# z of tiles 6 to 13 as three fp32r products of split operands, with raw weights kept in late rows of t_sb

## The chip, the cores and the metric

The kernel runs on the 8 cores of one Trainium2 chip, one image of the batch on each core. The metric is device microseconds of the slowest core. Nothing is exchanged between the cores.

## The reference, cut to what matters

```python
# x: (8, 256, 80, 80) f32, one image per core
h = (x - mean) * (gamma * rsqrt(var + eps)) + beta         # per channel
X = rfft2(h); h = irfft2(X * (alpha_real + 1j*alpha_imag)) # per channel
res2 = h
t = conv1x1(h, pi_w, pi_b)                                 # 256 -> 256
y = gelu(dwconv3(t, dw_w, dw_b))                           # 3x3, per channel
y = conv1x1(y, fpw_w, fpw_b)
y = gelu(conv1x1(y, ffn1_w, ffn1_b))                       # 256 -> 512
y = conv1x1(y, ffn2_w, ffn2_b)                             # 512 -> 256
h = conv1x1(y, po_w, po_b) + res2
out = conv1x1(h, post_w, post_b) + x
```

Since alpha is one number for a channel, the real part is a scaling of h, and the imaginary part is a fixed transform along W, the same for every row of the image: a Toeplitz matrix that takes even columns to odd ones and odd to even ones. The kernel calls its result z, and res2 = affine(x) + gain_z * z.

## The kernel before, in words

**Weights.** The products of fpw and ffn1 (w1), and of ffn2, po and post (w2), are multiplied out on the chip at the start, so that after the gelu of the 3x3 there are two matrices left: w1 (256 to 512) and w2 (512 to 256), beside pi and post. Each of the four is split into a high part in fp32r and the rest, also in fp32r (`_h`, `_l`), and so is every moving operand. One product is then three fp32r matmuls, high by high, low by high and high by low (PASSES, in `products`, lines 313 to 320).

**Tiles.** The image is cut by rows: TILE_ROWS is 4, twelve times 6, and 4, so 14 tiles, of 480 pixels (the first and last 320). 256 channels are two chunks of 128 partitions (KC = 2).

**Stages of a tile on TensorE.**
- `z_stage(t)`, lines 326 to 341: x comes a second time, already transposed, as `xw_sb` (120 partitions: 3 rows of 40 columns; 4 blocks of 256 channels: 2 groups of 3 rows by even and odd). For each of 2 channel chunks, 2 groups and 2 parities one f32 matmul with the 120x128 block of xw_sb as weights and 120 columns of `toep_sb` moving. 8 calls a tile; in tiles 0 and 13 there are 2 rows to a group, so 80 columns. The result lies in `z_ps`.
- `t1_stage`: pi times res (res_h, res_l, the split res2), 12 matmuls into `t_ps`.
- `w1_stage`: w1 times g1 (g_h, g_l, the split gelu of the 3x3), 24 matmuls into `f_ps`, four chunks through two banks.
- `post_stage` and `w2_stage`: post times res and w2 times g2 (the split second gelu) into the same `out_ps`, 12 and 24 matmuls. w2 goes by halves of g2: q = 0 and q = 1.

**Order.** The orders are written out by hand, one list for each engine, and the waits are on semaphores. From n = 6 on TensorE does t1(n - 1), z(n), w1(n - 4), post(n - 4), w2(n - 4).

**ScalarE.** `affine` (line 508, x_sb in place), `res_high` (517), `take_t1` (530 and 532: t_ps into the padded image `t1_sb`, called t_sb in the profile, and into acc_sb), `gelu1` (542) and its copy to g1_h (545), `gelu2` (558) and its copy to g2_h (562). In step n: take_t1(n - 1), gelu2(n - 4, 0), gelu2(n - 4, 1), res_high(n), affine(n + 1), gelu1(n - 3).

**VectorE.** `res2` (691: adds z to x_sb), `res_low` (697), `taps` (724: eight of the nine taps of the 3x3, in place in acc_sb; the tiles 2 to 11 go in pairs, called units, four taps in an even step and four in an odd one), `split_g1` (731), `split_g2` (738), `add_out` (749). In an even step split_g1(n - 4) comes first; in an odd tile it is already done at the end of the even step before it. `take_t1` of a tile waits for a split_g1, because acc_sb has two buffers.

**GpSimd** only sets zeros at the start: the warm-up operand and the pads of t1_sb (lines 832 to 834). **SP** issues all DMAs; xw_sb and x_sb have three slots each, and a slot of xw_sb is free when z of its tile is done.

**Start.** Raw weights arrive in `r_pi`, `raw1` (in g2_sb), `raw2`; `r_p` holds first the zeros of the warm-up, then the product of po and post. `make_b_out` (line 395, one-column f32 matmuls that give a bias) is the last reader of raw2 and r_p on TensorE. The prologue, up to n = 5, has an order of its own, in which tile 2 is the first pair's first half: taps(2, ...) there is unit 2, tiles 2 and 3.

Of the kernel before, what the change touches and what calls it, by code (L numbers as in the profile page):

```python
# [21 lines left out]
C, H, W = 256, 80, 80  # L22
E2 = 2 * C
# [23 lines left out]
TAPS = [(0, -1), (0, 1), (-1, -1), (-1, 0), (-1, 1), (1, -1), (1, 0), (1, 1)]  # L47
CONV_STEPS = KC * len(TAPS)
PASSES = [(0, 0), (1, 0), (0, 1)]
EPS = 1e-5  # L50
BN_STEPS = 4 + KC + 1 + 2 * 3 + 4

# [42 lines left out]
def conv_block_program(nc, x, xw, vec, toep, raw_pi, raw_w1, raw_w2, out):  # L95
# [11 lines left out]
    with ctx:  # L107
# [8 lines left out]
        post_hl = [sb(f"post_{s}", [128, KC, C], f32r) for s in "hl"]  # L116
        w1_hl = [sb(f"w1_{s}", [128, KC, E2], f32r) for s in "hl"]
        w2_hl = [sb(f"w2_{s}", [128, KE, C], f32r) for s in "hl"]
        r_pi = sb("r_pi", [128, KC, C])
        raw2 = sb("raw2", [128, raw_w2.shape[1]])  # L120
        r_p = sb("r_p", [128, KC, C])
        toep_sb = sb("toep_sb", [GROUP * HW, 2, GROUP * HW])
        vecs = sb("vecs", [128, NVEC])
        bn = sb("bn", [128, 11, KC])
# [7 lines left out]
                at += k * n  # L132
            return found

        r_post, r_po, r_ffn2 = views(raw2, [(KC, C), (KC, C), (KC, E2)])


        xw_sb = sb("xw_sb", [GROUP * HW, XW_SLOTS, GROUPS * 2, C])
        x_sb = sb("x_sb", [128, X_SLOTS, KC, NPX])
# [1 line left out]
        res_h = sb("res_h", [128, RES_SLOTS, KC, NPX], f32r)  # L141
        res_l = sb("res_l", [128, RES_SLOTS, KC, NPX], f32r)
        t1_sb = sb("t1_sb", [128, KC, H + 2, W + 2])
        acc_sb = sb("acc_sb", [128, 2, KC, PAIR_PX])
        g1_h = sb("g1_h", [128, KC, NPX], f32r)
        g1_l = sb("g1_l", [128, KC, NPX], f32r)
# [1 line left out]
        g2_h = sb("g2_h", [128, KE, NPX], f32r)  # L148
        g2_l = sb("g2_l", [128, KE, NPX], f32r)

        raw1 = g2_sb[:, :, :].rearrange("p k n -> p (k n)")[:, 0:raw_w1.shape[1]]
        r_fpw, r_ffn1 = views(raw1, [(KC, C), (KC, E2)])
        zeros = r_p[:, :, :].rearrange("p k n -> p (k n)")
# [27 lines left out]
        pi_split, post_split = sem("pi_split"), sem("post_split")  # L181
        w1_split, w2_split = sem("w1_split"), sem("w2_split")
        z_done = sem("z_done")
        affine_done = sem("affine_done")
        res2_done = sem("res2_done")
        res_h_done = sem("res_h_done")
# [45 lines left out]
        @block.sync  # L232
        def _(sp):
            def load_xw(t):
                if exists(t):
                    wait_for(sp, z_done, t - XW_SLOTS, KC, KC)
                    part = TILE_ROWS[t] // GROUPS * HW
                    sp.dma_start(xw_sb[0:part, t % XW_SLOTS, :, :], xw[0, t, 0:part]) \
                        .then_inc(xw_loaded[t % XW_SLOTS], 16)

            def load_x(t):
                if exists(t):
                    wait_for(sp, res_l_done, t - X_SLOTS, 1, 1)
                    sp.dma_start(x_sb[:, t % X_SLOTS, :, 0:npx(t)], rows_of(x, t)) \
                        .then_inc(x_loaded[t % X_SLOTS], 16)

            def load_xres(t):
                if exists(t):
                    wait_slot(sp, out_stored, t - 2)
                    sp.dma_start(xres_sb[:, t % 2, :, 0:npx(t)], rows_of(x, t)).then_inc(xres_loaded[t % 2], 16)  # L250

            def store(o, first, stop):
                wait_for(sp, out_added, o, KC, stop)
                sp.dma_start(rows_of(out, o)[:, slice(first, stop)], xres_sb[:, o % 2, slice(first, stop), 0:npx(o)]) \
                    .then_inc(out_stored[o % 2], 16)
            def load_vec():
                sp.dma_start(vecs[:, :], vec).then_inc(vecs_loaded, 16)

            def load_toep():
                sp.dma_start(toep_sb[:, :, :], toep).then_inc(toep_loaded, 16)  # L260

            def load_pi():
                sp.dma_start(r_pi[:, :, :].rearrange("p k n -> p (k n)"), raw_pi).then_inc(pi_loaded, 16)

            def load_raw1():
                sp.dma_start(raw1, raw_w1).then_inc(raw1_loaded, 16)

            def load_raw2():
                sp.dma_start(raw2[:, :], raw_w2).then_inc(raw2_loaded, 16)

            load_toep()
            load_pi()
            load_xw(0)
            load_vec()
            load_raw1()
            load_x(0)
            load_x(1)
            load_xw(1)
            load_xw(2)
            load_x(2)  # L280
            load_x(3)
            load_raw2()
            load_xw(3)
            load_x(4)
            load_xres(0)
            load_xw(4)
            load_xw(5)
            load_xw(6)
            load_xw(7)
            load_xres(1)  # L290
            load_x(5)
            load_x(6)
            load_x(7)
            for n in range(5, TILES + LAST_LAG):
                if n > 5:
                    load_xw(n + 2)
                    load_x(n + 2)
                o = n - LAST_LAG
                if o < TILES - 1:
                    store(o, 0, KC)  # L300
                else:
                    for k in range(KC):
                        store(o, k, k + 1)
                load_xres(o + 2)
            wait_slot(sp, out_stored, TILES - 2)
            sp.wait_ge(out_stored[(TILES - 1) % 2], 16 * ((TILES - 1) // 2 + KC))
# [3 lines left out]
        def _(pe):  # L310
# [15 lines left out]
            def z_stage(t, first=0, stop=KC):  # L326
                if not exists(t):
                    return
                if t == 0:
                    pe.wait_ge(toep_loaded, 16)  # L330
                wait_slot(pe, xw_loaded, t)
                rows = TILE_ROWS[t] // GROUPS
                for c in range(first, stop):
                    wait_for(pe, res2_done, t - 1, KC, 1 + c)
                    z = z_ps[c][:, 0:npx(t)].rearrange("p (e n) -> p e n", e=2)
                    for g in range(GROUPS):
                        for e in range(2):
                            last = mm(z[:, 1 - e, g * rows * HW:(g + 1) * rows * HW],  # L338
                                      xw_sb[0:rows * HW, t % XW_SLOTS, 2 * g + e, c * 128:(c + 1) * 128],
                                      toep_sb[0:rows * HW, e, 0:rows * HW], start=True, stop=True)  # L340
                    last.then_inc(z_done, 1)
# [149 lines left out]
        def _(act):  # L491
# [29 lines left out]
            def take_t1(t):  # L521
                if not exists(t):
                    return
                if t == 0:
                    act.wait_ge(pads_zeroed, 2)
                wait_for(act, g1_l_done, 2 * (t // 2) - 3, 1, 1)
                for k in range(KC):
                    wait_for(act, t1_ready, t, KC, 1 + k)
                    src = t1_ps[k][:, 0:npx(t)]
                    activation(t1_rows([t], k), image_rows(src), ACT.Identity,  # L530
                               bias=v("pi_b", k)).then_inc(t1_taken, 1)
                    activation(acc([t], k), src, ACT.Identity, bias=bn_col(centre_b, k),  # L532
                               scale=tap_w(0, 0, k)).then_inc(t1_taken, 1)
# [42 lines left out]
            def copy_w2(b):  # L576
                act.wait_ge(w2_made, b + 1)
                activation(flat(w2_hl[0])[:, b * 512:(b + 1) * 512], out_ps2[:, b, :], ACT.Copy) \
                    .then_inc(w2_copied, 1)
            bn_root()  # L580
            affine(0)
            copy_w1(0)
# [25 lines left out]
            gelu2(1, 0)  # L608
            gelu2(1, 1)
            take_t1(4)  # L610
            gelu1(2)
            for n in range(6, TILES + LAST_LAG):
                t, s, g, u = n, n - 1, n - FF_LAG + 1, n - FF_LAG
                take_t1(s)
                gelu2(u, 0)
                gelu2(u, 1)
                res_high(t)
                affine(t + 1)
                gelu1(g)

# [2 lines left out]
        def _(dve):  # L623
# [130 lines left out]
            def take_b_out():  # L754
                take_bias(b_out, KC, b_out_ps, VEC["post_b"], b_out_made, b_out_taken)

            dve.wait_ge(vecs_loaded, 16)
            bn_program()
            split_pi()
# [34 lines left out]
            split_g2(1, 0)  # L794
            taps(2, 4, 6)
            split_g2(1, 1)
            taps(2, 6, 8)
            for n in range(6, TILES + LAST_LAG):
                t, u, o = n, n - FF_LAG, n - LAST_LAG
# [16 lines left out]
                if exists(t):  # L816
                    res_low(t)
                    taps(unit, late, end)
                    if not opens_pair(u + 1):
                        split_g1(u + 1)  # L820
                else:
                    if not opens_pair(u + 1):
                        split_g1(u + 1)
                    taps(unit, late, max(late, end - 2))
                    add_out(u)
                    split_g2(u + 1, 0)
                    taps(unit, max(late, end - 2), end)


        @block.gpsimd  # L830
        def _(pool):
            nc.gpsimd.memset(zeros, 0.0).then_inc(zeros_set, 1)
            nc.gpsimd.memset(t1_sb[:, :, 1:H + 1, 0:W + 2:W + 1], 0.0).then_inc(pads_zeroed, 1)
            nc.gpsimd.memset(t1_sb[:, :, 0:H + 2:H + 1, :], 0.0).then_inc(pads_zeroed, 1)


# [56 lines left out]
```

## Time and profile before

| | |
|---|---|
| median of 3 runs | 269.65 us (268.52 to 285.29) |
| the profiled execution's own time | 269.56 us |
| its span on the slowest core (core 4) | 267.8 us |
| spans of the eight cores | 264.5 to 267.8 us |
| mean granted TensorE clock of core 4 | 0.987 |
| TensorE, weight loads, VectorE, ScalarE busy | 96%, 84%, 84%, 60% |

The span runs from the first to the last instruction of a core. TensorE's busy time is that of matmuls, which overlap; weight loads run beside them. Names of tiles in the profile leave out numbers: z_ps for z_ps0 and z_ps1, t_sb for t1_sb, g_h for g1_h and g2_h, f_ps for f1_ps.

### The profile page before, as it was taken

The page shows a single profiled execution, that of the slowest core. Times are in us where ns is not written, and L with a number is a line of the kernel's source. Part 1 is how long each engine was busy: PE and PEld are TensorE (multiplying, and loading weights), DVE is VectorE, ACT ScalarE, POOL GpSimd, SP SyncE. Part 2 cuts the span into 40 slices and gives each one's busy share as a digit, 9 for nine tenths or more (in the row PEclk, how much of TensorE's full clock was granted, in tenths as well). Part 3 has the DMA queues.
Part 4 walks back from the last instruction along what each step waited for, and adds up shares of the span by engine and source line. Part 5 has one row for each costly group of instructions (what it writes and reads, how often), then busy time and mean ns, then how long its engine had stood idle before and what let it go on. Part 6 is the DMA issues. An engine that isn't in the chain of part 4 may idle for free.

```text
span 267.8 us, 3512 instructions; the slowest of 8 cores (264.5 to 267.8 us)
## 1 busy us (share of the span) xinstructions
PE 256.6 (96%) x1310; PEld 225.2 (84%) x1310; DVE 225.4 (84%) x282; ACT 161.0 (60%) x234; POOL 1.5 (1%) x7
## 2 busy tenths in 40 slices
PE   8769997999999999999999999999999999999995
PEld 6458897897888888888988988889888888888895
DVE  0558999999979999789997899988899958899632
ACT  1376885838267567657485693756937376364550
POOL 2000000000000000000000000000000000000000
PEclk9979999799999999999999999999999999999999
DMA  6998947221625425254252332301204022040311
GB/s 142 244 236 252 235 110 222 76 72 50 155 68 183 113 75 146 73 181 108 81 147 76 106 99 71 119 0 73 73 2 148 0 76 73 5 142 2 122 75 49
DMA packets 13979, 28.67 MB, mean 107 GB/s; under 512 B 1107, under 2 KB 11979, under 8 KB 13835
## 3 DMA queue, kind: packets, MB, share of 16 engines
q1 hardware_dynamic: 13963, 28.45, 37.3%
q8 instruction: 10, 0.16, 0.3%
q14 instruction: 6, 0.05, 0.1%
HBM read 21.90 MB, written 6.55 MB: 106 GB/s over the span
## 4 chain that ended last, share of the span: by engine, by line
PE 91%; DMA 4%; issue 2%; ACT 1%; SPq 1%; DVE 1%; ACTq 0%
PE out_ps L318 39%; PE f_ps L318 26%; PE t_ps L318 14%; PE z_ps L338 9%; DMA x_sb<-in_x 4%; PE out_ps L445 1%; PE f_ps L435 1%; PE f_ps L427 1%; PE out_ps L395 1%; ACT x_sb L508 0%; DVE res_l L697 0%; ACT res_h L517 0%; ACT g_sb L558 0%; DVE x_sb L691 0%; DVE xres_sb L749 0%
## 5 line engine op out<-in xcount | busy, mean ns | idle before, releaser
L724 DVE SCALAR_TENSOR_TENSOR acc_sb<-t_sb,vecs,acc_sb 128x960 f32<-128x960 f32 (+2 forms) x144 | 129.0, 951 | 2.5 <-ACT acc_sb L532 2.5
L558 ACT ACTIVATE g_sb<-f_ps,b 128x480 f32<-128x480 f32 (+1 forms) x56 | 35.6, 639 | 38.3 <-PE f_ps L318 38.1
L318 PE MATMUL f_ps<-g_h,w_h 128*128 128x480 f32 (+1 forms) x112 | 42.4, 378 | 0.8 <-ACT g_sb L558 0.4
L318 PE MATMUL f_ps<-g_h,w_l 128*128 128x480 f32 (+1 forms) x112 | 41.4, 369 | 0.0
L318 PE MATMUL out_ps<-g_l,w_h 128*128 128x480 f32 (+1 forms) x112 | 41.4, 369 | 0.0
L318 PE MATMUL out_ps<-g_h,w_l 128*128 128x480 f32 (+1 forms) x112 | 41.3, 369 | 0.0
L318 PE MATMUL f_ps<-g_l,w_h 128*128 128x480 f32 (+1 forms) x112 | 41.3, 369 | 0.0
L318 PE MATMUL out_ps<-g_h,w_h 128*128 128x480 f32 (+1 forms) x112 | 41.1, 367 | 0.0
L738 DVE TENSOR_TENSOR g_l<-g_sb,g_h 128x960 fp32r<-128x960 f32 (+1 forms) x28 | 30.8, 1104 | 10.6 <-ACT g_h L562 10.6
L530 ACT ACTIVATE t_sb<-t_ps,vecs 128x480 f32<-128x480 f32 (+1 forms) x28 | 18.0, 643 | 20.6 <-DVE g_l L731 17.6
L542 ACT ACTIVATE acc_sb<-acc_sb 128x480 f32<-128x480 f32 (+1 forms) x28 | 15.7, 581 | 22.8 <-DVE acc_sb L724 22.7
L338 PEld LDWEIGHTS z_ps<-toep_sb,xw_sb 120*128 120x128 f32 (+1 forms) x224 | 27.5, 193 | 0.7
L562 ACT ACTIVATE g_h<-g_sb 128x960 fp32r<-128x960 f32 (+1 forms) x28 | 27.2, 970 | 0.9
L338 PE MATMUL z_ps<-toep_sb,xw_sb 120*128 120x120 f32 (+1 forms) x224 | 27.5, 275 | 0.0
L318 PE MATMUL t_ps<-res_h,pi_h 128*128 128x480 f32 (+1 forms) x56 | 22.2, 397 | 4.6 <-DVE res_l L697 2.4
L318 PEld LDWEIGHTS f_ps<-g_h,w_h 128*128 128x128 f32 x112 | 21.0, 188 | 4.3 <-ACT g_sb L558 0.8
L731 DVE TENSOR_TENSOR g_l<-acc_sb,g_h 128x960 fp32r<-128x960 f32 (+1 forms) x14 | 15.5, 1106 | 10.3 <-ACT g_h L545 10.3
L318 PEld LDWEIGHTS out_ps<-g_h,w_h 128*128 128x128 f32 x112 | 21.0, 188 | 2.9
L318 PEld LDWEIGHTS out_ps<-g_h,w_l 128*128 128x128 f32 x112 | 21.0, 188 | 2.8
L318 PEld LDWEIGHTS f_ps<-g_l,w_h 128*128 128x128 f32 x112 | 21.0, 188 | 2.7
L318 PEld LDWEIGHTS out_ps<-g_l,w_h 128*128 128x128 f32 x112 | 21.0, 188 | 2.7
L318 PEld LDWEIGHTS f_ps<-g_h,w_l 128*128 128x128 f32 x112 | 21.0, 188 | 2.5
(67 smaller groups left out, 340.0 us busy)
## 6 DMA issues: line engine op xcount, KB each, us to landing
x_sb<-in_x SPq DMA_DIRECT2D x12, 480.0 KB, 4.6
xw_sb<-in_xw SPq DMA_DIRECT2D x12, 480.0 KB, 6.4
xres_sb<-in_x SPq DMA_DIRECT2D x12, 480.0 KB, 3.9
out<-xres_sb SPq DMA_DIRECT2D x12, 480.0 KB, 3.0
raw<-in_raw_w SPq DMA_DIRECT2D x1, 1024.0 KB, 9.8
g_sb<-in_raw_w SPq DMA_DIRECT2D x1, 768.0 KB, 7.6
xw_sb<-in_xw SPq DMA_DIRECT2D x2, 320.0 KB, 4.8
x_sb<-in_x SPq DMA_DIRECT2D x2, 320.0 KB, 6.3
```

Source lines behind the costliest of these rows:

```text
L318: ins = mm(dst, stat[i][a], mov[i][b], start=(first and i == 0 and p == 0), stop=(last and i == n - 1 and p == len(PASSES) - 1))
L338: last = mm(z[:, 1 - e, g * rows * HW:(g + 1) * rows * HW], xw_sb[0:rows * HW, t % XW_SLOTS, 2 * g + e, c * 128:(c + 1) * 128], toep_sb[0: ...
L395: last = mm(b_out_ps[:, 2 * o:2 * o + 1], w[:, q, o * 128:(o + 1) * 128], v(b, q), start=(i == 0 and q == 0), stop=(i == 1 and q == KC - 1))
L427: last = mm(b1_ps[:, 2 * o:2 * o + 1], r_ffn1[:, q, o * 128:(o + 1) * 128], v("fpw_b", q), start=(q == 0), stop=(q == KC - 1))
L435: last = mm(p_ps[:, k * C:(k + 1) * C], r_po[:, q, k * 128:(k + 1) * 128], r_post[:, q, :], start=(q == 0), stop=(q == KC - 1))
L530: activation(t1_rows([t], k), image_rows(src), ACT.Identity, bias=v("pi_b", k)).then_inc(t1_taken, 1)
L542: activation(g, g, ACT.Gelu).then_inc(gelu1_done, 1)
L558: activation(g2_sb[:, c, 0:npx(t)], f1_ps[c % 2][:, 0:npx(t)], ACT.Gelu, bias=b1[:, c:c + 1]).then_inc(gelu2_done, 1)
L562: activation(g2_h[:, two, 0:npx(t)], g2_sb[:, two, 0:npx(t)], ACT.Copy).then_inc(g2_h_done, 1)
L724: stt(a, t1_rows(tiles, k, dh, dw), tap_w(dh, dw, k), a, ALU.mult, ALU.add) \
L731: tt(g1_l[:, :, 0:npx(t)], acc([t]), g1_h[:, :, 0:npx(t)].bitcast(f32), ALU.subtract).then_inc(g1_l_done, 1)
L738: tt(g2_l[:, two, 0:npx(t)], g2_sb[:, two, 0:npx(t)], g2_h[:, two, 0:npx(t)].bitcast(f32), ALU.subtract).then_inc(g2_l_done, 1)
```

## The change

From tile 6 on (FIRST_SPLIT_Z) z is made of three fp32r matmuls for each f32 one: the transposed tile xw_sb and toep_sb are each split into high and low fp32r parts (xw_h, xw_l, toep_h, toep_l). ScalarE makes the high part (`toep_high`, `xw_high`), VectorE the low one (`toep_low`, `xw_low`), once for the Toeplitz and once a tile for x, one tile ahead of z. xw_h and xw_l have one buffer each, so the split of tile t waits for z of tile t - 1.

The room for the four new tensors comes from r_pi, raw2 and r_p, which are now views of rows 41 and on of t1_sb (the rows of tiles 7 and on, FIRST_LATE). The pads of those rows are zeroed by GpSimd only after the last reader of the raw weights, and take_t1(7) waits for that.

```diff
+FIRST_LATE = 7
+FIRST_SPLIT_Z = 6
...
-        r_pi = sb("r_pi", [128, KC, C])
-        raw2 = sb("raw2", [128, raw_w2.shape[1]])
-        r_p = sb("r_p", [128, KC, C])
+        toep_hl = [sb(f"toep_{s}", [GROUP * HW, 2, GROUP * HW], f32r) for s in "hl"]
...
+        late_rows = [t1_sb[:, k, 1 + TILE_AT[FIRST_LATE]:, :].rearrange("p r w -> p (r w)") for k in range(KC)]
+        raw2 = late_rows[0][:, 0:raw_w2.shape[1]]
+        r_post, r_po, r_ffn2 = views(raw2, [(KC, C), (KC, C), (KC, E2)])
+        r_p, r_pi = views(late_rows[1][:, 0:2 * KC * C], [(KC, C), (KC, C)])
...
+        xw_h = sb("xw_h", [GROUP * HW, GROUPS * 2, C], f32r)
+        xw_l = sb("xw_l", [GROUP * HW, GROUPS * 2, C], f32r)
...
             def z_stage(t, first=0, stop=KC):
...
                 wait_slot(pe, xw_loaded, t)
+                if t >= FIRST_SPLIT_Z:
+                    pe.wait_ge(toep_split, 2)
+                    pe.wait_ge(xw_h_done, t - FIRST_SPLIT_Z + 1)
+                    pe.wait_ge(xw_l_done, t - FIRST_SPLIT_Z + 1)
...
                         for e in range(2):
+                            if t >= FIRST_SPLIT_Z:
+                                x_hl = [m[0:rows * HW, 2 * g + e, c * 128:(c + 1) * 128] for m in (xw_h, xw_l)]
+                                last = products(z[:, 1 - e, g * rows * HW:(g + 1) * rows * HW], [x_hl],
+                                                [[m[0:rows * HW, e, 0:rows * HW] for m in toep_hl]], True, True)
+                                continue
...
             def take_t1(t):
...
+                if t == FIRST_LATE:
+                    act.wait_ge(pads_zeroed, 4)
...
+            def toep_high():
+                activation(toep_hl[0][:, :, :], toep_sb[:, :, :], ACT.Copy).then_inc(toep_split, 1)
+
+            def xw_high(t):
+                if not exists(t):
+                    return
+                wait_slot(act, xw_loaded, t)
+                if t > FIRST_SPLIT_Z:
+                    wait_for(act, z_done, t - 1, KC, KC)
+                p = TILE_ROWS[t] // GROUPS * HW
+                activation(xw_h[0:p], xw_sb[0:p, t % XW_SLOTS, :, :], ACT.Copy).then_inc(xw_h_done, 1)
...
             take_t1(4)
+            toep_high()
+            xw_high(6)
             gelu1(2)
             for n in range(6, TILES + LAST_LAG):
...
                 res_high(t)
+                xw_high(t + 1)
                 affine(t + 1)
                 gelu1(g)
...
+            def toep_low():
+                dve.wait_ge(toep_split, 1)
+                tt(toep_hl[1][:, :, :], toep_sb[:, :, :], toep_hl[0][:, :, :].bitcast(f32), ALU.subtract) \
+                    .then_inc(toep_split, 1)
+
+            def xw_low(t):
+                if exists(t):
+                    dve.wait_ge(xw_h_done, t - FIRST_SPLIT_Z + 1)
+                    p = TILE_ROWS[t] // GROUPS * HW
+                    if t > FIRST_SPLIT_Z:
+                        wait_for(dve, z_done, t - 1, KC, KC)
+                    tt(xw_l[0:p], xw_sb[0:p, t % XW_SLOTS, :, :], xw_h[0:p].bitcast(f32), ALU.subtract) \
+                        .then_inc(xw_l_done, 1)
...
             taps(2, 4, 6)
             split_g2(1, 1)
+            toep_low()
+            xw_low(6)
             taps(2, 6, 8)
             for n in range(6, TILES + LAST_LAG):
...
                     res_low(t)
                     taps(unit, late, end)
+                    xw_low(t + 1)
                     if not opens_pair(u + 1):
                         split_g1(u + 1)
...
         def _(pool):
             nc.gpsimd.memset(zeros, 0.0).then_inc(zeros_set, 1)
-            nc.gpsimd.memset(t1_sb[:, :, 1:H + 1, 0:W + 2:W + 1], 0.0).then_inc(pads_zeroed, 1)
-            nc.gpsimd.memset(t1_sb[:, :, 0:H + 2:H + 1, :], 0.0).then_inc(pads_zeroed, 1)
+            late = 1 + TILE_AT[FIRST_LATE]
+            nc.gpsimd.memset(t1_sb[:, :, 1:late, 0:W + 2:W + 1], 0.0).then_inc(pads_zeroed, 1)
+            nc.gpsimd.memset(t1_sb[:, :, 0:1, :], 0.0).then_inc(pads_zeroed, 1)
+            pool.wait_ge(w2_made, 2)
+            pool.wait_ge(b_out_made, 1)
+            pool.wait_ge(pi_split, 2)
+            pool.wait_ge(post_split, 2)
+            nc.gpsimd.memset(t1_sb[:, :, late:H + 1, 0:W + 2:W + 1], 0.0).then_inc(pads_zeroed, 1)
+            nc.gpsimd.memset(t1_sb[:, :, H + 1:H + 2, :], 0.0).then_inc(pads_zeroed, 1)
```

## Rows read from the trace of the kernel before

**Rows 1.** The page's head: span, then busy us, share, instructions.

```profile
span 267.8 us, 3512 instructions; the slowest of 8 cores (264.5 to 267.8 us)
PE 256.6 (96%) x1310; PEld 225.2 (84%) x1310; DVE 225.4 (84%) x282; ACT 161.0 (60%) x234; POOL 1.5 (1%) x7
```

**Rows 2.** The chain that ended last, in order: start us, us, what.

```profile
34.62 3.46 PE out_ps L445 x16
...
43.54 1.68 PE out_ps L395 x16
...
46.96 4.41 PE t_ps L318 x12
...
74.78 2.62 PE t_ps L318 x12
77.39 1.78 PE z_ps L338 x16
...
79.18 5.45 PE f_ps L318 x24
...
129.93 1.78 PE z_ps L338 x16
...
136.92 7.81 PE out_ps L318 x36
...
199.63 1.75 PE z_ps L338 x16
...
214.44 1.75 PE t_ps L318 x12
216.19 0.37 issue
```

**Rows 3.** Stretches: busy us of each engine, granted clock, DMA share, GB/s.

```profile
46.96:51.37 4.41, 4.41 (x14) 3.69 (x15) 4.41 (x8) 3.68 (x6) 0.00 (x0) 0.61 0.41 115
...
114.66:149.52 34.86, 34.86 (x178) 30.60 (x177) 31.84 (x33) 22.80 (x32) 0.00 (x0) 1.00 0.40 114
```

**Rows 4.** Groups by form, TensorE: busy us, mean ns, idle before.

```profile
L338 PE MATMUL z_ps<-toep_sb,xw_sb 120*128 120x120 f32 x192 | 23.7, 276 | 0.0
...
L338 PE MATMUL z_ps<-toep_sb,xw_sb 80*128 80x80 f32 x32 | 3.8, 272 | 0.0
```

**Rows 5.** Timeline of weight loads after z(13): start us, us, what.

```profile
201.15 0.19 PEld L318 LDWEIGHTS f_ps<-g_h,w_h 128*128 128x128 f32 x1
201.26 0.19 PEld L318 LDWEIGHTS f_ps<-g_h,w_l 128*128 128x128 f32 x1
```

**Rows 6.** Groups by form, ScalarE.

```profile
L562 ACT ACTIVATE g_h<-g_sb 128x960 fp32r<-128x960 f32 x24 | 24.2, 1008 | 0.8
```

**Rows 7.** Timeline of ScalarE, steps 6, 9 and 9: [idle before, releaser].

```profile
75.12 0.61 ACT L542 ACTIVATE acc_sb<-acc_sb 128x480 f32<-128x480 f32 x1 [6.68 <-DVE acc_sb L724]
...
129.84 0.66 ACT L530 ACTIVATE t_sb<-t_ps,vecs 128x480 f32<-128x480 f32 x1 [4.32 <-DVE g_l L731]
...
143.46 0.61 ACT L542 ACTIVATE acc_sb<-acc_sb 128x480 f32<-128x480 f32 x1 [2.54 <-DVE acc_sb L724]
```

**Rows 8.** Timeline of VectorE, before step 6 and in steps 8 to 10.

```profile
71.62 4.59 DVE L724 SCALAR_TENSOR_TENSOR acc_sb<-t_sb,vecs,acc_sb 128x960 f32<-128x960 f32 x4
77.92 1.16 DVE L731 TENSOR_TENSOR g_l<-acc_sb,g_h 128x960 fp32r<-128x960 f32 x1 [1.71 <-ACT g_h L545]
...
118.67 1.16 DVE L738 TENSOR_TENSOR g_l<-g_sb,g_h 128x960 fp32r<-128x960 f32 x1 [1.30 <-ACT g_h L562]
...
128.66 1.15 DVE L731 TENSOR_TENSOR g_l<-acc_sb,g_h 128x960 fp32r<-128x960 f32 x1
...
140.07 1.15 DVE L738 TENSOR_TENSOR g_l<-g_sb,g_h 128x960 fp32r<-128x960 f32 x1
141.14 1.15 DVE L697 TENSOR_TENSOR res_l<-x_sb,res_h 128x960 fp32r<-128x960 f32 x1
...
146.26 1.16 DVE L731 TENSOR_TENSOR g_l<-acc_sb,g_h 128x960 fp32r<-128x960 f32 x1 [1.71 <-ACT g_h L545]
```

More of the change, by code:

```diff
@@ L133, in views @@
             return found
-        r_post, r_po, r_ffn2 = views(raw2, [(KC, C), (KC, C), (KC, E2)])
         xw_sb = sb("xw_sb", [GROUP * HW, XW_SLOTS, GROUPS * 2, C])
@@ L183, in conv_block_program @@
         z_done = sem("z_done")
+        toep_split = sem("toep_split")
+        xw_h_done, xw_l_done = sem("xw_h_done"), sem("xw_l_done")
         affine_done = sem("affine_done")
@@ L268, in load_raw2 @@
             def load_raw2():
-                sp.dma_start(raw2[:, :], raw_w2).then_inc(raw2_loaded, 16)
+                sp.dma_start(raw2, raw_w2).then_inc(raw2_loaded, 16)
             load_toep()
```

## The prediction

> **What bounds the kernel now.** The page comes first: of a span of 267.8 us TensorE is busy 256.6, VectorE 225.4 and ScalarE 161.0 [rows 1]. Busy is not bound, so the chain of waits comes next, in order of time. From tile 6 on it stays on TensorE: t1 of one tile 2.62 us, z of the next 1.78, w1 5.21, post and w2 together 7.81, and again, 17.43 us a tile, each piece starting where the last one ends [rows 2]. The reader is to see that nothing lies between the pieces. So whatever z gains or loses on TensorE from tile 6 on is gained or lost in the span, unless another engine then comes late. The stretch of two tiles from 114.66 to 149.52 says how late they may come: VectorE is busy 31.84 of 34.86 us and ScalarE 22.80 [rows 3]. VectorE is the one to watch.
>
> The profiled execution took 269.56 us, 1.8 over its span and 0.1 from the median of 269.65, so sums made against it need no correction.
>
> **z on TensorE.** z of a tile is 8 calls in f32, and each is recorded as two instructions: 16 a tile, 224 in all [rows 4]. 16 in 1.78 us is 111 ns each. The changed z has 8 times three products, 24 instructions with 24 weight loads, on the same 120 columns.
>
> What sets the 111 ns? If it were the columns, fp32r would win. The fp32r products of t1 take 2.62/12 = 218 ns for 480 columns and 1.75/12 = 146 ns for the 320 of tile 13, so 0.45 ns a column; the f32 ones of line 445 take 3.46/16 = 216 ns for 256, so 0.84 ns a column [rows 2]. By columns z of a tile would go from 16 x 101 ns to 24 x 55 ns.
>
> But the narrow f32 rows don't go by columns. Tile 13 has 80 columns and its z takes 1.75 us, 109 ns each; the one-column products of line 395 take 1.68/16 = 105 ns each [rows 2, 4]. From 120 columns to 1 the pace falls by 6 ns. All of these change their weights with every instruction, so I read 105 to 111 ns as the pace at which 128 columns of weights can be changed, and the streaming of 120 columns as hidden under it.
>
> Does that pace hold for fp32r weights? No fp32r product here has fewer than 320 columns, so the trace doesn't show it directly. The nearest row is the head of w1 after z: the first fp32r weight load starts at 201.15, the second, waiting for nothing but the first, at 201.26 [rows 5]. That is 110 ns, the f32 pace. So 24 instructions take between 24 x 105 = 2.52 us and 24 x 111 = 2.67 us. I take 109 ns, the pace of the 80-column rows, whose streaming time (80 x 0.84 = 67 ns) is nearest to that of 120 fp32r columns (55 ns): 2.62 us.
> - Tiles 6 to 12: 7 x (2.62 - 1.78) = +5.88 us (5.2 to 6.2).
> - Tile 13: 2.62 - 1.75 = +0.87 us (0.77 to 0.92).
>
> The Trainium skill, page "TensorE: Matmul & The Clock Gate", section "Back-to-back issue gap", speaks for less: it gives about 81 ns for each pair of weight load and matmul at 128 columns, sustained. By it z would be 24 x 81 = 1.94 us and the time about 273 (a rival, below); the nearest rows of this trace, at 105 to 111 ns, do not show that pace for 4-byte weights.
>
> **The splits.** xw_high is one ScalarE copy of 1024 columns a tile. A copy to fp32r of 960 takes 1.008 us [rows 6], so 1.08. It stands after res_high, where ScalarE later waits 2.54 us for the taps in one tile and 4.32 us for VectorE in the next [rows 7]; hidden. xw_low is a VectorE subtraction of 1024 columns. One of 960 takes 1.15 us and the next one starts 1.07 after it [rows 8], so 1.14 a tile, 2.28 per two tiles: 31.84 + 2.28 = 34.1 us, under 34.86 and further under the 36.5 that two tiles will take. So VectorE doesn't become the bound in the mean; what counts is where the 1.14 us falls.
> - Odd tile to even: before split_g1(6) VectorE waits 1.71 us for ScalarE [rows 8]. xw_low falls into that wait. Hidden.
> - Even tile to odd: split_g1(5) starts at 128.66 with no wait and would end at 130.95 instead of 129.81. w1(5) needs it at 131.71, and comes 0.84 later itself. Hidden. VectorE then runs 1.14 us later through tile 9: the second half of g2_l ends at 141.22 + 1.14 = 142.4, while the second half of w2 starts at 136.92 + 2.6 + 2.6 = 142.1, plus 0.84. 0.6 us to spare [rows 2, 8]. Then VectorE's wait for g2_h in the next even tile (1.30 us, the row at 118.67) puts it back in step.
>
> z(t+1) needs xw_l(t+1) too. The taps ahead of xw_low(10) end at 146.26 - 1.71 = 144.55, so it ends at 144.55 + 2 x 1.14 = 146.8, and z(10) starts at 129.93 + 17.43 + 0.84 = 148.2: 1.4 us to spare.
>
> **Where a wait does come.** The first split stands badly. toep_low (240 columns, a quarter of 960: 0.3 us) and xw_low(6) stand ahead of taps(2, 6, 8), which start at 71.62; ScalarE is idle for 6.68 us before 75.12 [rows 7, 8], so its two copies are done in time. All behind moves by 0.3 + 1.14 = 1.44 to 1.5 us: the last taps of unit 2, gelu1(2) on ScalarE, split_g1(2). split_g1(2) ended at 77.92 + 1.16 = 79.08 and w1(2) started at 79.18 [rows 2, 8]: no slack. Now it ends at about 80.55 and w1(2) can start at 80.64, while z(6) ends at 77.39 + 2.62 = 80.01. TensorE waits +0.63 us, once (0.58 to 0.73 at the ends of the z price).
>
> The second is at w1(10). It already waits 0.37 us at 216.19, because no z stands between t1(13) and it [rows 2]. VectorE comes there 1.14 us later by xw_low(13) and TensorE 0.87 later by z(13): +0.27 us more.
>
> **The rest, at nothing.** The extra waits on TensorE stand ahead of z while the queue still holds t1. The raw weights in late rows of t_sb come by the same transfers in the same order on SP's queue. The zeroing of the late pads on POOL (all of POOL is 1.5 us [rows 1]) waits for b_out_made, which line 395 gives at 45.2, and take_t1(7), which waits for it, comes some 50 us after. A few tenths either way if it disturbs VectorE at 45 to 50 us, where VectorE has little slack.
>
> **Sum:** 5.88 + 0.87 + 0.63 + 0.27 = +7.65: 269.56 + 7.65 = 277.2 us. With 105 ns it is 276.6, with 111 ns 277.5, with neither wait at all and 105 ns 275.5; if the 0.6 us in odd tiles is missed by as much in three tiles, 279.3.
>
> **The rivals.**
> - **fp32r weights change faster than f32 ones**, so that z goes by columns: the case that ends not slower. For it: that pair is the head of a burst, where the first load may hold start-up time that later ones don't. Against: the 110 ns [rows 5]. Decides from 74 ns on (24 x 74 = 1.78). At 55 ns z falls to 1.32 us, 0.46 less. But the time doesn't follow: at tile 6 split_g1(2) still comes at 80.55, so +1.47 there; after that VectorE needs 34.1 + 0.5 us (what xw_low leaves of the 1.71 us wait, which hangs on its own taps) = 34.6 per two tiles against TensorE's 33.9, so only 0.2 is gained per two tiles, 0.7 in all; at w1(10) some 1.1 us more wait. 269.56 + 1.47 - 0.7 + 1.1 = 271.4. At 81 ns, the figure of the page named above: 0.16 + 1.31 at tile 6, 1.15 for the later z, 0.95 at w1(10): 273.1. All of it within 2% of before.
> - **Narrow fp32r products run slower than wide ones**, at f32's two instructions for each product: 24 x 222 = 5.33 us, +3.55 a tile: 269.56 + 8 x 3.55 = 298. For it: no narrow fp32r row exists. Against: at 320 and 480 columns the pace is proportional to the columns with nothing left over.
> - **The clock falls in the new z.** t1(3) took 4.41 us instead of 2.62 at a granted clock of 0.61, partly at the lower of the two levels (1.2 GHz), after 1.68 us of one-column products and 1.74 us of idling [rows 2, 3]. In the new z the array streams half of the time. If the w1 behind each z paid the same 1.8 us: +14, 291 us. Against: the array never idles in it, and it is far from as thin as one-column products.
>
> **How the numbers follow.** The forecast 0.74, faster weights 0.15, slow narrow products 0.07, the clock 0.04. The likeliest gives 277.2, its own range 275.5 to 279.3. To leave out no more than 2 in 10 the range goes down to the second case: 270.5 to 279.3; the last two (0.11) stay outside. Two per cent, about what a measurement of this kernel tells from no change, is 264.3 to 275.0. Slower 0.80 (the forecast but 0.05 of it, and the last two); within 2% 0.18 (the second case and some of the forecast's lower edge); faster 0.02, since VectorE would hold back even the best z.
>
> **What would show it.** In the trace after: z of a tile as 24 instructions in about 2.6 us, weight loads 105 to 111 ns apart, t1, w1, post and w2 unchanged; a wait of 0.6 us before w1(2), none in tiles 7 to 13, about 0.6 before w1(10); xw_low in the 1.71 us wait. The prediction is wrong if z takes under 2 us or over 3, or if TensorE waits for xw_l or g_l in every tile.

## The result and the profile after

The change made the kernel slower: 279.1 and 279.5 us against 268.5 to 269.7 before, a ratio of 1.0383 (95% interval 1.0355 to 1.0411), so +10.3 us where +7.65 was forecast.

In some executions of any of these kernels a die runs at a lower clock and the time is some per cent longer, so all times here are from the other executions, and rows of the changed kernel, whose profiled execution had this on cores 2 and 3, are from the other six cores. The chain that ended last on core 5, in order of time, columns as in [rows 2]:

```profile
74.37 2.62 PE t_ps L326 x12
76.99 2.63 PE z_ps L326 x24
79.62 0.42 issue
80.04 5.45 PE f_ps L326 x24
...
93.33 2.62 PE t_ps L326 x12
95.95 0.17 issue
96.12 2.86 PE z_ps L326 x24
98.99 5.26 PE f_ps L326 x24
...
114.72 2.62 PE z_ps L326 x24
...
223.45 1.76 PE t_ps L326 x12
225.21 0.13 issue
225.34 5.45 PE f_ps L326 x24
```

The chain is still on TensorE, and z of tiles 6 and 8 is 24 instructions in 2.62 us, as the sum had it. Tile 7 is different: there is a wait of 0.17 us ahead of z, and z itself takes 2.86. Tiles 9, 11 and 13 show the same pair. w1(2) waits 0.42, w1(10) only 0.13 where it waited 0.37 [rows 2].

The first weight loads of z(7), and the first one of z(8), which has not to wait, on the same core (columns as in [rows 5]):

```profile
96.09 0.19 PEld L326 LDWEIGHTS z_ps<-toep_h,xw_h 120*128 120x128 f32 x1 [0.55 <-issue]
96.20 0.19 PEld L326 LDWEIGHTS z_ps<-toep_h,xw_l 120*128 120x128 f32 x1
96.31 0.19 PEld L326 LDWEIGHTS z_ps<-toep_l,xw_h 120*128 120x128 f32 x1
...
114.35 0.19 PEld L326 LDWEIGHTS z_ps<-toep_h,xw_h 120*128 120x128 f32 x1
```

The loads of z(7) are 110 ns apart, the distance of the one pair in [rows 5]. The first one starts 0.55 us after the last one of t1 has ended, and only with z itself. In tile 8 it starts at 114.35, 0.37 us before t1 ends at 114.72. So a stage that has to wait also loses the loading of its first weights under the stage before it; z is 0.24 us longer each time that it waits, and not where it doesn't.

VectorE on core 5 ahead of z(7), columns as in [rows 8]:

```profile
90.13 4.60 DVE L758 SCALAR_TENSOR_TENSOR acc_sb<-t_sb,vecs,acc_sb 128x960 f32<-128x960 f32 x4
94.65 1.22 DVE L802 TENSOR_TENSOR xw_l<-xw_sb,xw_h 120x1024 fp32r<-120x1024 f32 x1
95.78 1.15 DVE L765 TENSOR_TENSOR g_l<-acc_sb,g_h 128x960 fp32r<-128x960 f32 x1
```

xw_low(7) ends at 95.87, and t1, the stage before z, at 95.95. The low part is there when TensorE's turn comes, but too late for the queue to run on: the first load starts 0.22 us after the end of xw_low, and should have started 0.37 us before the end of t1. By these rows z needs its low part about 0.6 us before t1 ends (an estimate), and it came 0.08 us before.

Where the 10 us went is best read from one stretch that no startup disturbs: from the start of z(6) to the end of the chain. Before, it is 187.6 to 188.0 us on all eight cores (77.39 [rows 2] to 265.30 on the core shown). After, it is 197.0 to 197.2 on four of the six cores, +9.2 us, and 198.9 on the other two. On core 0, one of the two, the chain has

```profile
75.11 2.63 PE z_ps L326 x24
77.73 0.60 issue
78.33 7.00 PE f_ps L326 x24
```

and the stretches of it (columns as in [rows 3])

```profile
75.11:77.73 2.62, 2.62 (x24) 2.48 (x23) 0.91 (x2) 2.30 (x4) 0.00 (x0) 1.00 0.00 0
77.73:81.50 3.77, 3.17 (x10) 2.69 (x10) 3.77 (x6) 2.35 (x4) 0.00 (x0) 0.64 0.28 109
```

w1(2) takes 7.00 us where others take 5.45, at a granted clock of 0.64, partly at the lower level of 1.2 GHz, after z and the wait. The rival of the falling clock is real, but in this execution once and on two of the six cores; since the slowest core counts, it is in the time. No w1 or t1 behind z(6) shows it in the eight cores of before.

### The profile page after: what moved, and what is told of

It is laid out like the page before. It is cut to its first block, busy times and chain, and to the rows that moved or that the text cites. A ratio compares the mean times of both kernels' runs of the same rounds, so it can differ in the third digit from the quotient of the medians.

```text
span 290.8 us, 3684 instructions; the slowest of 8 cores (274.4 to 290.8 us)
## 1 busy us (share of the span) xinstructions
PE 282.8 (97%) x1374; PEld 251.7 (87%) x1374; DVE 235.7 (81%) x291; ACT 169.0 (58%) x243; POOL 1.6 (1%) x9
## 4 chain that ended last, share of the span: by engine, by line
PE 93%; DMA 2%; DVE 2%; issue 1%; ACT 0%; SPq 0%; DVEq 0%; ACTq 0%
PE out_ps L326 38%; PE f_ps L326 26%; PE t_ps L326 13%; PE z_ps L326 8%; PE z_ps L355 4%; DMA vecs<-in_vec 2%; PE out_ps L462 1%; PE f_ps L452 1%; PE f_ps L444 1%; PE out_ps L412 1%; DVE x_sb L725 0%; DVE res_l L731 0%; ACT res_h L534 0%; ACT g_sb L577 0%; DVE xres_sb L783 0%
## 5 line engine op out<-in xcount | busy, mean ns | idle before, releaser
L326 PE MATMUL f_ps<-g_h,w_h 128*128 128x480 f32 (+1 forms) x112 | 45.0, 401 | 0.2 <-ACT g_sb L577 0.2
L326 PE MATMUL f_ps<-g_l,w_h 128*128 128x480 f32 (+1 forms) x112 | 44.0, 393 | 0.0
L326 PE MATMUL f_ps<-g_h,w_l 128*128 128x480 f32 (+1 forms) x112 | 43.9, 392 | 0.0
L326 PE MATMUL out_ps<-g_h,w_h 128*128 128x480 f32 (+1 forms) x112 | 43.0, 384 | 0.0
L725 DVE SCALAR_TENSOR_TENSOR x_sb<-z_ps,bn,x_sb 128x480 f32<-128x480 f32 (+1 forms) x28 | 18.6, 689 | 10.3 <-PE z_ps L326 9.3
L326 PEld LDWEIGHTS f_ps<-g_h,w_h 128*128 128x128 f32 x112 | 23.2, 207 | 3.5 <-ACT g_sb L577 0.7
L326 PEld LDWEIGHTS f_ps<-g_l,w_h 128*128 128x128 f32 x112 | 23.1, 206 | 2.8
L326 PEld LDWEIGHTS f_ps<-g_h,w_l 128*128 128x128 f32 x112 | 23.2, 207 | 2.6
L783 DVE SCALAR_TENSOR_TENSOR xres_sb<-out_ps,b_out,xres_sb 128x480 f32<-128x480 f32 (+1 forms) x28 | 18.2, 685 | 5.2 <-PE out_ps L326 5.2
L326 PE MATMUL t_ps<-res_h,pi_l 128*128 128x480 f32 (+1 forms) x56 | 22.3, 398 | 0.0
```

What stands on the lines that cost most here:

```text
L326: ins = mm(dst, stat[i][a], mov[i][b], start=(first and i == 0 and p == 0), stop=(last and i == n - 1 and p == len(PASSES) - 1))
L725: stt(y, z, bn_col(gain_z, k), y, ALU.mult, ALU.add).then_inc(res2_done, 1)
L783: stt(y, out_ps[k][:, 0:npx(t)], b_out[:, k:k + 1], y, ALU.add, ALU.add).then_inc(out_added, 1)
```

## The experiments

Line numbers of rows are those of each kernel, so that z, w1 and the rest have others than in [rows 2]; the tiles' names tell them.

**The placement alone** (e1_place). All calls of the splits are left out, z is f32.

```diff
-            toep_high()
-            xw_high(6)
...
-            toep_low()
-            xw_low(6)
...
-                            if t >= FIRST_SPLIT_Z:
+                            if False:
```

> Raw weights in late rows of t_sb, but z in f32 and no splits. Theory: the placement is free, so the time of the kernel before, 268.5 to 269.7 us. Rival: the placement or the later zeroing of pads carries part of the 10 us that the change cost; then 270 or more.

Measured: ratio 1.000 (0.997 to 1.003). In the stretch from z(6) on it is 188.2 to 188.5 us on the eight cores, +0.45: w1 of a tile takes 5.25 us and post and w2 together 7.85, each 0.03 to 0.04 us longer than before (7.81 [rows 2] for post and w2, and for w1 the line below, of the same chain). So the placement is as good as free, and carries 0.45 of the 9.2.

```profile
131.71 5.21 PE f_ps L318 x24
```

**The splits alone** (e2_splits). The splits are made, z is f32 and waits for none.

> All splits of x and Toeplitz on ScalarE and VectorE are made, but z is computed in f32 and waits for none of them. Theory: they cost only the delay of w1(2), 1.45 us, and some 1.1 us more at w1(10): 271 to 272 us. Rival: VectorE becomes the bound under the added 1.14 us a tile, and the wait comes back in every tile: 274 us or more.

Measured: 273.9 us, a single time, 2 us above the theory and just under the rival's 274. The chain on core 1:

```profile
114.41 1.78 PE z_ps L351 x16
116.19 2.67 PE f_ps L326 x12
118.88 0.67 ACT g_sb L573
119.58 1.02 ACT g_h L577
120.62 1.16 DVE g_l L768
...
130.69 1.13 DVE xw_l L798
131.82 1.03 DVE g_l L761
...
149.91 1.78 PE z_ps L351 x16
```

From z(8) at 114.41 to z(10) at 149.91 are 35.50 us, where TensorE alone would need 34.86 [rows 3]. The chain now goes over VectorE, and once in two tiles over TensorE and ScalarE: half of w1, then its gelu, then split_g2. VectorE is busy 34.05 us of the 35.50, as summed; what the sum missed is that its wait of 0.88 us for g2_h, which stands behind half of w1, is part of the same loop. So the rival's mechanism holds here: VectorE is the bound. Under the new z of 2.62 us a tile (two tiles in 37.1 us) this loop is hidden again.

**The products alone** (e3_products). Only tile 6 is split, later tiles use its parts.

```diff
-                    pe.wait_ge(xw_h_done, t - FIRST_SPLIT_Z + 1)
-                    pe.wait_ge(xw_l_done, t - FIRST_SPLIT_Z + 1)
+                    pe.wait_ge(xw_h_done, 1)
+                    pe.wait_ge(xw_l_done, 1)
...
-                xw_high(t + 1)
...
-                    xw_low(t + 1)
```

> z of tiles 6 to 13 as three fp32r products, but all from the split of tile 6 (the splits of the later tiles are left out, so z of tiles 7 to 13 is that of other data). Theory: the pace of 24 weight loads at 109 ns sets z: 2.62 us a tile, none of the 0.18 us waits and longer z in odd tiles that the changed kernel's trace shows; 6.75 us for z and 0.4 to 0.7 at w1(2): 276 to 276.6 us. Rival: the products are cheap and the waits cost the time: under 273 us.

Measured: 276.7 to 278.8 us, ratio 1.031 (1.025 to 1.037). From z(6) on it is 195.65 us on the two cores whose clock never falls, +7.75: 6.8 for z, 0.6 at w1(2), 0.7 for w1 and w2, which run 0.03 to 0.05 us longer each, less the 0.37 of w1(10), which no longer waits. On the core that ended last it is 198.8, with two long w1:

```profile
75.98 2.62 PE z_ps L326 x24
78.60 0.59 issue
79.19 7.01 PE f_ps L326 x24
...
96.67 2.63 PE z_ps L326 x24
...
206.82 2.61 PE z_ps L326 x24
209.43 6.84 PE f_ps L326 x24
```

No wait in front of z(7), and z(7) back at 2.63. The products carry most of the loss, and on this core the clock the rest: 1.56 us each time, the second time with no wait at all, behind z(13), whose 24 instructions stream 80 columns each.

**xw_low earlier** (e4_early). In even steps xw_low(t + 1) stands ahead of the last two taps.

```diff
+                    if not opens_pair(u + 1):
+                        xw_low(t + 1)
                     taps(unit, late, end)
-                    xw_low(t + 1)
+                    if opens_pair(u + 1):
+                        xw_low(t + 1)
```

> The changed kernel with xw_low of the odd tiles moved ahead of the last two taps of the even step. Theory: the 0.18 us wait and the 0.24 us longer z in four odd tiles come from xw_low ending just behind z's turn; both go, 1.7 us less than the changed kernel, about 277.4 us. Rival: VectorE is late anyhow and the wait moves to w1 or w2 of the same tile: no gain, 279 us.

Measured: 277.0 to 278.4 us, median 277.85, ratio 1.032 (1.028 to 1.036), 1.5 us less than the changed kernel. Since both times hold falls of the clock on some cores, the stretch is the better measure. From z(6) on it is 196.1 us on the four cores without a fall of the clock, 1.0 under the 197.1 of the changed kernel. On core 0, one of them, no odd z waits and every z takes 2.61 to 2.63 us; 0.6 of the 1.7 us is given back, 0.2 at w1(2) (0.59 against 0.42 on core 5 of the changed kernel) and 0.4 at w1(10), which waits 0.53 us now that TensorE comes sooner. The theory holds: the wait and the longer z go together, and both were due to xw_low.

**What sets the 109 ns.** Three edits of the kernel with the products alone: half of the weight columns, half of the moving columns, two products instead of three.

```diff
-                                last = products(z[:, 1 - e, g * rows * HW:(g + 1) * rows * HW], [x_hl],
+                                last = products(z[0:64, 1 - e, g * rows * HW:(g + 1) * rows * HW], [x_hl],
...
-  x_hl = [m[0:rows * HW, 2 * g + e, c * 128:(c + 1) * 128] for m in (xw_h, xw_l)]
+  x_hl = [m[0:rows * HW, 2 * g + e, c * 128:c * 128 + 64] for m in (xw_h, xw_l)]
```

> As the kernel with all z from the split of tile 6, but each product with 64 columns of weights instead of 128 (half of the channels of z are left out). Theory: the 109 ns are the loading of 128 columns of weights; with 64 columns the pace falls to the streaming time of 120 columns, 55 to 60 ns, z to 1.3 to 1.45 us, and the time by 9 us to 267 or 268. Rival: 109 ns is a fixed price of an instruction pair: z stays at 2.62 us and the time at 276.5.

```diff
-  [[m[0:rows * HW, e, 0:rows * HW] for m in toep_hl]]
+  [[m[0:rows * HW, e, 0:rows * HW // 2] for m in toep_hl]]
```

> As the kernel with all z from the split of tile 6, but each product streams 60 columns instead of 120 (half of the pixels of z are left out). Theory: streaming is hidden under the weight load, z of a tile falls only from 2.62 to 2.5 or 2.6 us and the time stays at 276 to 276.5. Rival: the columns set the pace, z halves to 1.3 us and the time falls by some 10 us.

```diff
+            def two_products(dst, stat, mov):
+                mm(dst, stat[0], mov[0], start=True, stop=False)
+                return mm(dst, stat[1], mov[0], start=False, stop=True)
```

> As the kernel with all z from the split of tile 6, but two products instead of three (high x times low Toeplitz is left out): 16 weight loads a tile, as many as f32 has instructions. Theory: z takes 16 x 109 ns = 1.75 us, what f32 takes, and the time is that of the kernel before plus the delay at w1(2): 269 to 270 us. Rival: fp32r products are dearer or cheaper than f32 instructions: z differs from 1.75 by over 0.2 us.

Measured: 64 weight columns: z in 1.41 us, 59 ns an instruction, and 269.1 to 270.4 us (ratio 1.002, 0.999 to 1.005). 60 moving columns: z in 2.60 us, as good as unchanged. Two products: w1 starts 1.73 us after the end of t1, 108 ns an instruction, and 271.1 us, a single time. So a change of 128 columns of 4-byte weights takes 108 to 111 ns, f32 or fp32r, with 60 to 120 columns streaming under it. The two chains, first 64 weight columns, then 60 moving ones:

```profile
79.82 6.99 PE f_ps L326 x24
...
97.27 1.41 PE z_ps L326 x24
98.68 5.25 PE f_ps L326 x24
```

```profile
114.52 2.60 PE z_ps L326 x24
117.12 6.86 PE f_ps L326 x24
...
134.45 2.60 PE z_ps L326 x24
137.05 6.87 PE f_ps L326 x24
```

The times miss the expectations on both sides. With 64 columns 9 us should have gone, and it was 7: w1(2) waits 1.4 to 1.9 us for split_g1, since z(6) is over sooner and VectorE is as late as ever, and on four cores it then takes 7.0 us at a lower clock. Two products took 1 us more than expected, with the same wait, 1.0 to 1.6 us. With 60 moving columns the time should have stayed and rose to 284.3 us: on seven cores three to six w1 ran 1.55 us longer, on the eighth one. The stretches of one (columns as in [rows 3]):

```profile
114.52:117.12 2.60, 2.60 (x26) 2.60 (x25) 1.35 (x3) 1.34 (x3) 0.00 (x0) 1.00 0.41 151
117.12:120.50 3.38, 3.38 (x11) 2.78 (x11) 2.98 (x3) 0.66 (x1) 0.00 (x0) 0.52 0.10 34
```

The page calls TensorE busy for the whole of z, yet behind it the clock is granted at 0.52. Behind the 24 products of 120 columns (80 in tile 13) the clock fell on a core up to twice in an execution, with 60 columns up to six times, and behind the f32 z of the kernel before, from tile 6 on, not once. What in z brings it down, no run separates. At w1(2) a wait lies between, and there the clock falls behind the z of 64 weight columns too, so the wait may have its part in that one; behind the later z nothing waits, and with 64 weight columns the clock doesn't fall there.

**bf16 parts** (e8_bf16), with xw_low early.

```diff
-        xw_h = sb("xw_h", [GROUP * HW, GROUPS * 2, C], f32r)
-        xw_l = sb("xw_l", [GROUP * HW, GROUPS * 2, C], f32r)
+        xw_h = sb("xw_h", [GROUP * HW, GROUPS * 2, C], bf16)
+        xw_l = sb("xw_l", [GROUP * HW, GROUPS * 2, C], bf16)
```

> The changed kernel with xw_low of odd tiles early, and the split parts of x and Toeplitz in bf16 instead of fp32r (z is then good to some 16 bits). Theory in its strict form, the weight load goes by columns whatever the type: z stays at 2.62 us and the time at 277.6. Rival: it goes by bytes, or bf16 weights load at the pace of 81 ns or less that the Trainium skill's page TensorE: Matmul & The Clock Gate gives under Back-to-back issue gap: z at 1.4 to 1.95 us, and then VectorE holds the time at the 273.9 us of the kernel that makes the splits beside an f32 z.

Measured: 272.9 to 274.1 us, ratio 1.016 (1.010 to 1.022). The chain on core 5:

```profile
114.74 1.28 PE z_ps L327 x24
...
149.80 1.28 PE z_ps L327 x24
```

z takes 1.28 us, 53 ns an instruction, and two tiles take 35.06 us, 0.4 less than in the kernel with the splits alone: what TensorE gains here, VectorE holds back. The strict form of the theory (columns, whatever the type) falls: 2-byte weights load at least twice as fast.

**The subtractions on GpSimd** (e9_bf16_pool, e10_fp32r_pool). toep_low and xw_low are issued by GpSimd, in bf16 and in fp32r.

```diff
-                    tt(xw_l[0:p], xw_sb[0:p, t % XW_SLOTS, :, :], xw_h[0:p], ALU.subtract) \
+                    nc.gpsimd.tensor_tensor(xw_l[0:p], xw_sb[0:p, t % XW_SLOTS, :, :], xw_h[0:p], ALU.subtract) \
...
+            toep_low()
+            for t in range(FIRST_SPLIT_Z, TILES):
+                xw_low(t)
```

> bf16 split parts as in the kernel before, but the subtractions toep_low and xw_low on GpSimd, which is idle from tile 1 on. Theory: TensorE is the bound again; z of 1.28 us against 1.78 saves 0.5 us in seven tiles and nothing at tile 6, where w1(2) waits for split_g1 anyhow: 269 - 3.5 + up to 0.8 of longer wait at w1(10), 265.5 to 266.5 us. Rival: GpSimd is too slow for 1024 columns a tile, or it slows VectorE beside it, and z or w1 waits in every tile: 270 us or more.

> The changed kernel (fp32r) with only toep_low and xw_low moved to GpSimd. Theory: VectorE is as before, so w1(2) is not late any more and no z waits; what stays is 24 weight loads at 109 ns, 6.75 us, and one or two stretches at a lower clock on the slowest core: 275.5 to 277.5 us. Rival: the load on VectorE was what cost the time: 272 us or less.

Measured: 282.0 and 282.1 us in bf16 against 268.9 to 269.2 before, 283.8 in fp32r. The first is on its rival's side; the second, a single time, is beyond its theory and far from its rival, which had 272 or less. GpSimd and VectorE of the bf16 kernel, core 5:

```profile
90.17 3.06 POOL L889 TENSOR_TENSOR xw_l<-xw_sb,xw_h 120x1024 bf16<-120x1024 f32 x1 [16.70 <-ACT xw_h L610]
108.39 4.80 POOL L889 TENSOR_TENSOR xw_l<-xw_sb,xw_h 120x1024 bf16<-120x1024 f32 x1 [15.16 <-ACT xw_h L610]
```

```profile
91.13 6.50 DVE L759 SCALAR_TENSOR_TENSOR acc_sb<-t_sb,vecs,acc_sb 128x960 f32<-128x960 f32 x4
...
111.10 4.24 DVE L759 SCALAR_TENSOR_TENSOR acc_sb<-t_sb,vecs,acc_sb 128x960 f32<-128x960 f32 x2
```

Four tap instructions take 6.50 us where they take 4.60, and two 4.24 where they take 2.33: each of these subtractions on GpSimd costs VectorE 1.9 us (2.2 in fp32r), more than the 1.14 it takes on VectorE itself. The Trainium skill, page "SBUF — State Buffer", section "SBUF: two separate sides", has a rule for that: a VectorE instruction with two inputs from SBUF and a GpSimd one that reads SBUF take turns on a shared pair of ports, and the later one waits for the whole of the other. The taps are such instructions, and the rows agree: the whole delay is in the first of the four, which takes 3.12 us and ends at 94.25, 1.0 us after the subtraction at 93.23.

**bf16 where VectorE has room** (e11_even). Only tiles 8, 10 and 12 are split, whose xw_low falls into the 1.71 us wait of odd steps.

```diff
-FIRST_SPLIT_Z = 6
+SPLIT_Z = (8, 10, 12)
...
-                    xw_low(t + 1)
+                    if t + 1 in SPLIT_Z:
+                        if t + 1 == SPLIT_Z[0]:
+                            toep_low()
+                        xw_low(t + 1)
```

> bf16 split parts, but only for z of tiles 8, 10 and 12, whose subtraction falls into the 1.71 us wait of VectorE in odd steps; all other tiles keep the f32 z. Theory: the work on VectorE is covered, TensorE saves 0.5 us in three tiles: 1.5 us less than the kernel before, 267 to 267.5 us. Rival: VectorE has no cover in truth and the gain is given back in the tile behind: 268.5 to 269.5 us.

Measured: median of 268.1 against 268.8, between theory and rival, ratio 0.999 (0.997 to 1.001): no difference that can be told. From z(6) on it is 187.1 to 187.4 us on the eight cores, 0.5 to 0.8 less than before. The chain on core 0:

```profile
93.13 1.78 PE z_ps L356 x16
94.91 5.24 PE f_ps L327 x24
100.15 7.87 PE out_ps L327 x36
...
110.64 1.28 PE z_ps L327 x24
111.91 5.30 PE f_ps L327 x24
```

The three z save 1.5 us and nothing waits, so the cover is real. But every w1 and w2 of a tile is 0.03 to 0.09 us longer than before (5.21 and 7.81), as it was with the placement alone. Why they are, is open; no run changes only the addresses.

## Why the prediction was right

- **The pace of z** was the main term and is right: 2.62 us a tile from 24 instructions at 109 ns, 6.8 of the 9.2 us. The experiments show the reason too. 64 weight columns bring the pace to 59 ns, 60 moving columns leave it, two products give the time of f32. The Trainium skill, page "TensorE: Matmul & The Clock Gate", section "LDWEIGHTS (loading the stationary operand)", has the load go by columns of weights at 1.2 a nanosecond, by estimate 107 ns for 128; fp32r and f32 agree (108 to 111), bf16 does not (53 or less). For that the section "Weight-path perf modes" of the same page of the Trainium skill names a faster loading for types that are not FP32, with nothing to win for 4 bytes; fp32r behaves as FP32 does. The figure of 81 ns that the prediction weighed shows in no run: 4-byte weights are slower, 2-byte ones faster.
- **The wait at w1(2)** is there: 0.26 to 0.60 us on the six cores against 0.63.
- **No wait in tiles 7 to 13** was wrong, and is the largest miss: 0.42 us in each of four odd tiles, 1.7 us. The step weighed xw_l against z only for an even tile, where 1.4 us are to spare. By the same rows xw_low(9) would end at 128.66 + 1.14 = 129.80 and z(9) start at 129.93: 0.13 us to spare, where some 0.6 are needed. That extra waits ahead of z cost nothing "while the queue still holds t1" failed with it. e4_early removes the wait. One of the prediction's own signs of being wrong, a wait for xw_l in every tile, came out in every second tile.
- **w1(10)** waits 0.13 us, not 0.64: TensorE comes there later than was summed, by the waits in odd tiles. Without them, in e4_early, it is 0.53.
- **The placement at nothing** cost 0.45 us, less than a measurement of the whole can tell. In the changed kernel w1 and w2 run 0.03 to 0.05 us longer each, 0.6 in all.
- **The clock** was a rival with a chance of 0.04 and a price for all tiles. In truth it is a small term: in the changed kernel, e3_products and e4_early one or two stretches of some 1.55 us, on some cores.
- **VectorE as the next bound** was right in kind and too cheap: 34.6 us for two tiles forecast in the rival of faster weights, 35.5 measured with the splits alone and 35.06 with bf16. That rival, at 55 ns, had 271.4 us; bf16, at 53 ns, took 272.9 to 274.1.

In sum on a core without a fall of the clock: 6.8 (z) + 0.4 (w1(2)) + 1.7 (odd tiles) - 0.2 (w1(10)) + 0.6 (longer w1 and w2) = 9.3, of 9.2 measured. That is 1.6 us over the 7.65 of the forecast, and a core with one fall of the clock is some 3.3 us over it; the time as a whole is 2.65 us over.

The measured 279.3 is the very top of the stated range, and that it still lies inside is partly luck. The top was worked out from another miss, of g_l for the second half of w2 in three odd tiles, which did not come; what came was the wait for xw_l, the longer w1 and w2 and the fall of the clock, for which the sum had nothing.

## What to carry to other kernels

A narrow matmul with 128 columns of 4-byte weights costs the change of its weights, not its columns: look for the narrowest row in the trace, and count weight loads, before trading one f32 product for three fp32r ones. When a producer is moved into a queue, weigh its end against its consumer in every phase of the pattern, odd and even, and ask for a lead (here about 0.6 us before the stage ahead of the consumer ends), so that the consumer's first weights load ahead. A free engine is no cover if its instructions hold up the engine that is relieved.

## What the runs showed of the hardware that was not expected

- z in bf16 parts runs at 53 ns an instruction of 120 columns, half of the 109 ns of fp32r: the weight load of 2-byte operands is no bound here.
- Behind a z of 24 weight changes in 2.6 us the granted clock fell (0.52 in the stretch shown) although the matmuls followed each other without a gap, at some 1.55 us a time; with 60 columns on a core up to six times.
- A subtraction of 240 columns on GpSimd took 3.4 us beside VectorE's taps, one of 1024 columns 3.1 to 5.1 us in the two kernels, and it held up the taps meanwhile.
